# Dot-product interactions of 32 embedding fields: look-ups of eight fields by one-hot products in the first quarter, sums spread over four engines, new order of work

### What does this kernel compute?

```python
e = jnp.stack([tbl_0[ids[:, 0]], ..., tbl_31[ids[:, 31]]], axis=1)   # 512 x 32 x 64, f32
idx_i, idx_j = np.triu_indices(32, k=1)                              # 496 pairs
left = jnp.einsum('bpd,pde->bpe', e[:, idx_i, :], W)                 # W: 496 x 64 x 64
z = jnp.sum(left * e[:, idx_j, :], axis=-1)                          # 512 x 496
h = jnp.concatenate([z, dense_ctx], axis=1)                          # 512 x 512
h = jnp.maximum(h @ W_top1 + b_top1, 0.0)                            # 512
h = jnp.maximum(h @ W_top2 + b_top2, 0.0)                            # 256
y = h @ W_top3                                                       # 512 x 1
```

### What does the change do?

Field order: the eight listed fields become the last eight of the field order (the tables and the pair weights are laid out to match on the host). For the first quarter they are not gathered: their tables are loaded whole (125 partitions, 8 rows on each), the ids are broadcast, DVE makes one-hot matrices by comparison, and PE multiplies table by one-hot matrix, which gives the transposed rows directly. Because row groups need their other fields in rows form, the eight fields are only the multiplied side (`xt`) of row groups in that quarter.

Every group may be of any kind, set in each quarter by a letter in `ORDER`: C summed by PE, A by ACT, D by DVE, P by Pool (halving additions). Over all quarters there are 54 C, 56 A, 9 D and 9 P; before there were 64, 48, 16 and 0. All sums share one layout of `z`: row sums are added into the PSUM tile `zsum` by a product with the identity (`fold`), and one step moves `zsum` to `z`. Row buffers go from three to two; the order of gathers, of weight loads, of turns, reductions and layers is written out anew.

```diff
+HOT_FIELDS = [4, 6, 7, 14, 16, 18, 20, 24]
+FIELDS = [f for f in range(F) if f not in HOT_FIELDS] + HOT_FIELDS
+HOT_FROM = NP - len(HOT_FIELDS) // 2
+HOT_ROWS, HOT_PER = 1000, 8
+HOT_P = HOT_ROWS // HOT_PER
...
-    (COL, units(1, 0, None) + units(2, 0, 1)),
-    (COL, units(3, 0, 1, 2, None)),
-    (ROW, units(4, 0, 1, 2, 3)),
...
+    units(1, 0, None) + units(2, 0, 1),
+    units(3, 0, 1, 2, None),
+    units(14, 0, 1, 2, 3),
+    units(15, 0, 1, 2, 3),
+    units(4, 0, 1, 2, 3),
+    units(5, 0, 1, 2, 3),
...
-DVE_ROWS = [3, 6, 10, 15]
-ACT_ROWS = [i for i in range(NROW) if i not in DVE_ROWS]
...
-BATCH = 4
+ORDER = [
+    "h14 t1 t0 2A h15 t4 t2 t3 4A h12 h13 t6 24A t5 30C t7 31C 7A 27A t8 0C t9 8C 10C t10 9C t11 5A 11A 15A 18D "
+    "6C 13C r4 s18 28A 12D 14A 20A 29C 16C 3C 26C r4 s12 25A 19C +t12-15 22A 23C 21A 17C 1C r4 +t4-7",
+    "10C 4A 24A 7A 30C 2A 8C r4 f0 z0 5A 27A t8-11 25A 26C t0-3 19C 13C 11A 6C 17C r4 15A 18C 23C 22A 14A 29C 0C "
+    "r4 28A 31C 9C 16D 1C 20A 12C r4 s16 +t0-3 21A +t12-15 3C +t4-7",
+    "2A 25A 10C 1C 0C r4 7A t8-11 26C 31C 28A 21A r1 f1 16P 5A 22A 15A 29C z1 13C 20A 30C r4 19C 24A 23P 4A 17C "
+    "a0.1 18D 3D s18 a0.2 11A 9C 27A 8C r4 s3 +t8-11 6C +t12-15 12D 14A s12",
+    "a0.3 t4-7 31C 27A 17C a0.0 7A 4A 3P 6C r4 25A 5A 18P 2A r1 f2 9D 11A 29D s9 z2 14A b0 22A 24A a1.3 16P t0-3 "
+    "26P a1.0 20A 19C a1.2 28A 21A c0 23P 15A 1C a1.1 12P 0C 13P 8C b1 10D s29 30C r4 s10 c1",
+    "r4 f3 z3 a2.0 a2.1 a2.2 a2.3 b2 c2",
+]
...
+GOES = {way: [at for at in MAINS if WAY[at] == way] for way in "CADP"}
+COLS_TO = [sum(p <= part for p, _ in GOES["C"]) for part in range(PARTS)]
+NACT = len(GOES["A"]) // PARTS
+ACT_GROUPS = [g for part, g in GOES["A"] if part == 0]
...
+GATHERS = [[0, 1, 2, 3, 4, 5, 6, 7, 8, 9, 10, 11], [1, 5, 13, 12, 2, 15, 4, 14, 6, 7, 3, 0, 8, 10, 11, 9], [0, 1, 2, 3, 12,
+           13, 14, 15, 4, 5, 6, 7, 8, 9, 10, 11], [8, 9, 10, 11, 12, 13, 14, 15, 4, 5, 6, 7, 0, 1, 2, 3]]
...
+FIRST = ACT_GROUPS + [g for g in range(NG) if g not in ACT_GROUPS + INSIDE][:16 - NACT]
+SECOND = [g for g in range(NG) if g not in FIRST]
+PLACE = {g: (c, q) for c, gs in enumerate([FIRST, SECOND]) for q, g in enumerate(gs)}
+NZ = 4
+
+
+def z_place(g, half, i, o):
+    c, q = PLACE[g]
+    return 32 * (2 * (i % 2) + half) + 2 * q + o, 2 * c + i // 2
...
 ACT_BUFS = 6
 DVE_BUFS = 2
-ROW_BUFS = 3
+POOL_BUFS = 2
+ROW_BUFS = 2
 
...
+        hot = prod_col[:HOT_P].rearrange("p c h u b -> p (c h u b)").rearrange("p (f k b) -> p f k b", k=HOT_PER, b=PB)
+        hot_tables = [t[:HOT_P, i, :].rearrange("p (k d) -> p k d", d=D) for t in (z, w1) for i in range(NZ)]
+        hot_ids = prod_dve[:HOT_P].rearrange("p c e d -> p (c e d)")[:, :len(HOT_FIELDS) * PB].rearrange(
+            "p (f b) -> p f b", b=PB).bitcast(I32)
...
+            sp.dma_start(hot_ids, a["hot_ids"].rearrange("f b -> (f b)").unsqueeze(0).to_broadcast([HOT_P, len(HOT_FIELDS) * PB]
+                         ).rearrange("p (f b) -> p f b", b=PB)).then_inc(hot_ids_loaded, 16)
+            for i, f in enumerate(HOT_FIELDS):
+                sp.dma_start(hot_tables[i], a[f"tbl_{f}"].rearrange("(p k) d -> p k d", k=HOT_PER)
+                             ).then_inc(tables_loaded[i // 2], 16)
+            for k, g in enumerate(W_ORDER):
+                if k >= 10:
+                    sp.wait_ge(rows_loaded[0][GATHERS[0][min((k - 10) // 2 + 1, HOT_FROM - 1)]], 32)
...
+            sp.wait_ge(left_taken, max(SLOT[item] for item in SEQ if item[0] == "hot") + 1)
...
-                    pool.wait_ge(left_taken, SLOT["main", part - ROW_BUFS, NG - 1] + 1)
-                for n in range(NP):
+                    pool.wait_ge(left_taken, max(SLOT["main", part - ROW_BUFS, g] for g in range(NG)) + 1)
+                for n in GATHERS[part]:
                     for h in range(2):
-                        f = 2 * n + h
+                        f = FIELDS[2 * n + h]
                         pool.indirect_dma_start(
                             out=rows[:, part % ROW_BUFS, n, h, :], out_offset=None,
                             in_=a[f"tbl_{f}"],
                             in_offset=bass.IndirectOffsetOnAxis(ap=ids[:, part, f:f + 1].bitcast(U32), axis=0),
                         ).then_inc(rows_loaded[part % ROW_BUFS][n], 16)
+            if GOES["P"]:
+                pool.wait_ge(sums_zero, 1)
+            halved = 0
+            for i, (part, g) in enumerate(GOES["P"]):
+                if part >= 2:
+                    pool.wait_ge(folded, part - 1)
+                pool.wait_ge(left_taken, SLOT["main", part, g] + 1)
+                prod = prod_pool[:, i % POOL_BUFS, :, :]
+                width = D // 2
+                while width > 1:
+                    pool.tensor_tensor(prod[:, :, :width], prod[:, :, :width], prod[:, :, width:2 * width], ALU.add
+                                       ).then_inc(pool_halved, 1)
+                    halved += 1
+                    pool.wait_ge(pool_halved, halved)
+                    width //= 2
+                last = prod.rearrange("p (h u o) d -> p h u o d", h=2, o=2)
+                pool.tensor_tensor(sums_of(part, g), last[:, :, :, :, 0], last[:, :, :, :, 1], ALU.add
+                                   ).then_inc(pool_summed, 1)
...
+            dve.memset(sums[:], 0.0).then_inc(sums_zero, 1)
+            dve.wait_ge(row_no_ready, 1)
+            dve.wait_ge(hot_ids_loaded, 16)
+            for i in range(len(HOT_FIELDS)):
+                dve.tensor_tensor(hot[:, i, :, :], hot_ids[:, i, :].unsqueeze(1).to_broadcast([HOT_P, HOT_PER, PB]),
+                                  row_no[:].unsqueeze(2).to_broadcast([HOT_P, HOT_PER, PB]), ALU.is_equal
+                                  ).then_inc(hot_made, 1)
+
+            def take_hot(item):
+                _, part, n = item
+                dve.tensor_copy(xt[:, part, n, :], slot(item)[:, :PB]).then_inc(left_taken, 1)
...
-            def take_sums(item):
-                _, part = item
-                dve.tensor_copy(z[:, ZC:, cols(part)], slot(item)[:, :ZR * PB].rearrange("p (c b) -> p c b", b=PB)
-                                ).then_inc(left_taken, 1)
...
-                dve.wait_ge(reduce_done, NCOL * (part + 1))
-                dve.tensor_tensor(z[:, :ZC, cols(part)], zsum[:, :ZC * PB].rearrange("p (c b) -> p c b", b=PB),
+                dve.wait_ge(folded, part + 1)
+                dve.tensor_copy(z[:, :2, cols(part)], zsum[:, :2 * PB].rearrange("p (c b) -> p c b", b=PB))
+                dve.tensor_tensor(z[:, 2:, cols(part)], zsum[:, 2 * PB:].rearrange("p (c b) -> p c b", b=PB),
                                   dense[:, :, cols(part)], ALU.add).then_inc(z_done, 1)
...
+            def look_up(item):
+                _, part, n = item
+                i = 2 * (n - HOT_FROM)
+                pe.wait_ge(tables_loaded[n - HOT_FROM], 32)
+                pe.wait_ge(hot_made, i + 2)
+                for k in range(HOT_PER):
+                    for h in range(2):
+                        mm = pe.matmul(slot(item)[D * h:D * h + D, :PB], hot_tables[i + h][:, k, :], hot[:, i + h, k, :],
+                                       start=(k == 0), stop=(k == HOT_PER - 1), tile_position=(0, D * h))
+                mm.then_inc(left_done, 1)
...
-            def turn_sums(item):
-                _, part = item
+            def fold(part):
                 pe.wait_ge(act_summed, part + 1)
-                pe.wait_ge(dve_summed, NDVE * (part + 1))
-                for c in range(ZR):
-                    mm = pe.transpose(slot(item)[:, PB * c:PB * c + PB], sums[:, part % 2, P * c:P * c + P], ident[:])
-                mm.then_inc(left_done, 1)
+                if count("D", part):
+                    pe.wait_ge(dve_summed, count("D", part))
+                if count("P", part):
+                    pe.wait_ge(pool_summed, count("P", part))
+                for k in FOLDED[part]:
+                    mm = pe.matmul(zsum[:, PB * k:PB * k + PB], sums[:, part % 2, P * k:P * k + P], ident[:],
+                                   start=False, stop=(k == FOLDED[part][-1]))
+                mm.then_inc(folded, 1)
...
```

More of the change, by code:

```diff
@@ L51 @@
[L51 to L64, removed]
@@ new lines @@
+    units(15, 4, 5, 6, 7),
+    units(8, 0, 1, 2, 3),
+    units(8, 4, 5, 6, 7),
+    units(9, 0, 1, 2, 3),
+    units(9, 4, 5, 6, 7),
+    units(10, 0, 1, 2, 3),
+    units(9, 8, None) + units(10, 8, 9),
+    units(10, 4, 5, 6, 7),
+    units(11, 8, 9, 10, None),
+    units(11, 0, 1, 2, 3),
+    units(11, 4, 5, 6, 7),
+    units(14, 8, 9, 10, 11),
+    units(15, 8, 9, 10, 11),
+    units(12, 0, 1, 2, 3),
+    units(12, 4, 5, 6, 7),
+    units(12, 8, 9, 10, 11),
+    units(13, 0, 1, 2, 3),
+    units(13, 4, 5, 6, 7),
@@ L69 @@
+    units(13, 8, 9, 10, 11),
+    units(13, 12, None) + units(14, 12, 13),
+    units(15, 12, 13, 14, None),
 ]
 NG = len(GROUPS)
[L71 to L75, removed]
-DVE_ROWS = [3, 6, 10, 15]
-ACT_ROWS = [i for i in range(NROW) if i not in DVE_ROWS]
```

(186 more changed lines are left out.)

104 lines of the change are left out of this document (42 added, 62 removed).

### What did one profiled run look like?

The page is one execution under the profiler, slowest core; times in us unless marked ns, Lnnn a source line. Parts: engine busy times, 40 slices in busy tenths (PEclk is TensorE's granted clock), DMA queues, the critical chain, the costliest instruction groups (busy, mean ns, idle before and its releaser), DMA issues.

```text
span 235.3 us, 6349 instructions
## 1 busy us (share of the span) xinstructions
PE 207.6 (88%) x2020; PEld 130.1 (55%) x2020; DVE 189.8 (81%) x251; ACT 162.5 (69%) x1541; POOL 121.6 (52%) x134
## 2 busy tenths in 40 slices
PE   0157698999999899999998999999999999999985
PEld 0034255664466456644655667665864566447874
DVE  1032458999999999999999987879699999999432
ACT  2000790949899799599979974758946994999600
POOL 4777777777777777777777777775000000000000
PEclk9999999999999999999999999999999999999999
DMA  5377997811111011111111111111000000000000
GB/s 150 98 247 246 310 312 247 296 33 27 24 32 31 24 31 28 30 24 28 32 25 31 30 26 26 31 28 27 0 3 2 0 3 6 0 3 1 3 0 0
DMA packets 10022, 14.66 MB, mean 62 GB/s; under 512 B 3571, under 2 KB 3574, under 8 KB 9862
## 3 DMA queue, kind: packets, MB, share of 16 engines
q1 hardware_dynamic: 5894, 10.07, 12.7%
q0 software_dynamic: 4096, 4.20, 9.0%
HBM read 14.26 MB, written 0.00 MB: 61 GB/s over the span
## 4 chain that ended last, share of the span: by engine, by line
PE 48%; DVE 30%; issue 17%; DMA 2%; POOL 2%; DVEq 0%
PE left L408 14%; PE left L418 13%; DVE prod_col L319 10%; PE zsum L430 10%; DVE prod_act L302 9%; PE left L452 7%; PE left L463 3%; DVE prod_col L315 3%; DVE prod_dve L302 3%; DVE sums L351 2%; POOL rows L252 2%; DMA rows<-tbl_dram,ids 1%; DVE xt L284 1%; DMA ids<-ids_dram 1%; PE left L399 1%
## 5 line engine op out<-in xcount | busy, mean ns | idle before, releaser
L267 ACT ACTIVATE prod_act<-prod_act 128x64 f32<-128x64 f32 x768 | 158.6, 459 | 58.3 <-DVE prod_act L302 57.9
L267 ACT ACTIVATION_READ_ACCUMULATOR prod_act<-prod_act 128x1 f32 x768 | 154.0, 374 | 0.0
L252 POOL DMA_INDIRECT rows<-tbl_dram,ids x128 | 120.9, 945 | 40.4 <-issue 38.4
L418 PEld LDWEIGHTS left<-xt,w 64*128 64x128 f32 x1024 | 66.2, 196 | 32.3 <-DVE prod_col L319 10.9
L408 PE MATMUL left<-w,xt 64*128 64x512 f32 x256 | 72.5, 658 | 7.0 <-DVE xt L284 3.5
L319 DVE TENSOR_TENSOR prod_col<-left,xt 128x1024 f32<-128x1024 f32 (+3 forms) x80 | 70.7, 896 | 7.0 <-PE left L418 7.0
L418 PE MATMUL left<-xt,w 64*128 64x128 f32 x1024 | 73.0, 288 | 3.8 <-DVE xt L284 1.9
L302 DVE TENSOR_TENSOR prod_act<-left,rows 128x1024 f32<-128x1024 f32 x48 | 57.3, 1217 | 9.7 <-PE left L408 9.1
L408 PEld LDWEIGHTS left<-w,xt 64*128 64x128 f32 x256 | 20.8, 193 | 28.3 <-DVE prod_act L302 8.9
L430 PE MATMUL zsum<-prod_col,selector 128*32 128x256 f32 x512 | 31.0, 382 | 0.0
L399 PE MATMUL left<-ident,rows 128*128 128x128 f32 x64 | 14.4, 318 | 12.1 <-DMA rows<-tbl_dram,ids 11.9
(11 more groups left out here) (20 smaller groups left out, 16.6 us busy)
## 6 DMA issues: line engine op xcount, KB each, us to landing
w<-pair_w_dram SPq DMA_DIRECT2D x32, 256.0 KB, 3.3
rows<-tbl_dram,ids POOLq DMA_INDIRECT x128, 2.5
w<-w_top_dram SPq DMA_DIRECT2D x1, 1024.0 KB
w<-w_top_dram SPq DMA_DIRECT2D x1, 512.0 KB
dense<-dense_t_dram SPq DMA_DIRECT2D x16, 2.0 KB
ids<-ids_dram SPq DMA_DIRECT2D x1, 64.0 KB, 2.2
out_dram<-y SPq DMA_DIRECT2D x2, 0.5 KB
w<-w_top_dram SPq DMA_DIRECT2D x1, 1.0 KB
```

Of the source, the lines that this page charges most:

```text
L252: pool.indirect_dma_start(out=rows[:, part % ROW_BUFS, n, h, :], out_offset=None, in_=a[f"tbl_{f}"], in_offset=bass.IndirectOffsetOnAxis(a ...
L267: op = act.activation(p, p, ACT.Copy, accum_out=acc[:, 16 * j + e:16 * j + e + 1])
L418: mm = pe.matmul(slot(item)[:, col:col + PB], w[own, g, i, :], xt[own, part % 2, moving_of(unit, half), :], start=True, stop=True)
```

### How fast was the old version?

| | before |
|---|---|
| median time | 235.59 us |
| profiled execution, its own time | 237.09 us |
| span | 235.3 us |
| PE busy | 207.6 us (88%) |
| DVE busy | 189.8 us (81%) |
| ACT busy | 162.5 us (69%) |
| POOL busy | 121.6 us (52%) |
| DMA | 14.66 MB, mean 62 GB/s |
| chain that ended last | PE 48%, DVE 30%, issue 17%, DMA 2%, POOL 2% |

### Faster or slower?

Run time went up by 1.8%.

The changed kernel takes 239.77 us (median of 8 runs, 239.01 to 241.46) against 235.54 us before (8 runs, 235.19 to 237.01): ratio 1.0183, 95% interval 1.0149 to 1.0217. It is 4.2 us slower, where 222 us were forecast. A ratio compares only runs within 1.5% of a kernel's fastest, which leaves out five of the ten runs with all fields gathered and no others.

A forecast was written before the change was run, and what follows sets the result against it. From about 40 us on TensorE and VectorE together were taken to bound the kernel, before that the gathers. The sum was 235.6 - 10 - 4.8 - 2 + 3 = 222 us, range 214 to 231.

The forecast's parts named there:

- the first quarter to end about 10 us earlier: First quarter: 8 of 32 gathers go, about 10 us of issue, and PE does look-ups while otherwise idle; 10 us saved.
- 15 us in which PE was idle: First 24 us: PE is busy for 8.87 us, so some 15 us are empty and can take most look-up work.
- 3 us for table loads and look-ups that stay exposed: Start: 2 MB of table loads precede the weights and 2 to 3 us of PE look-ups stay exposed; adds 3 us.
- that is idle then: First quarter: eight comparisons of 1,024 columns, about 1.2 us each, fall on an idle VectorE.
- The look-ups' own time: First quarter on PE: 64 matmuls take 17 us at the slow rate if halves overlap, some 9 us at the fast.
- The selector products: PE, after the first quarter: column groups go from 64 to 54, taking 4.8 us of selector products away.
- The end: End of kernel: a transpose and copy go and the second layer stack moves ahead of the last fold; perhaps 2 us saved.
- little slack left: ACT: 8 more groups of about 3.4 us each, so it needs some 190 us and has little slack.
- The way to a slower kernel: Slow look-ups without overlap (over 30 us of PE) and two row buffers delaying the last two quarters: about 240 us; slower 0.06.

### Why was the prediction wrong?

**The main cause: the tables were loaded over 125 partitions.** The issue of the eight loads of 250 KB held the load queue until 14.2 us, with a DMA share of 0.50 and 143 GB/s from 8 to 16 us. PE, whose first work is a look-up, stood for 21.9 us; the first pair weight landed at 29.2 us, and ScalarE (ACT) got its first group at 32.7 us. With the tables padded to 128 partitions and nothing else changed, the loads were issued by 6.2 us, the DMA moved 376 GB/s from 8 to 16 us, and the kernel took 226.68 us instead of 239.77. That is 13.1 us, more than the whole loss of 4.2 us. The two profiled executions differ by 11.9 us: 9.0 us were won by ACT's last sums (215.1 instead of 224.1), all of it in the first quarter, and 2.9 us behind them, where the first top layer took 3.81 us instead of 6.58. With 126 partitions the loads were issued by 6.0 us and the kernel took 229.76 us, so the break lies between 125 and 126. What makes this difference was not shown.

**The step that failed: "the first quarter to end about 10 us earlier".** The forecast put the look-ups into 15 us in which PE was idle, and charged 3 us for table loads and look-ups that stay exposed. It did not ask when the look-ups' inputs are there. The first quarter ended at 80.6 us instead of 73.8, 6.8 us later instead of 10 us earlier: this term was wrong by 17 us, nearly all of the 17.8 us between forecast and measurement. The kernel's order puts a look-up first on PE, so the rows that had been gathered meanwhile (twelve gathers were done on Pool by 21.6 us) could not be used before it.

**The saving was there, behind two costs.** With the tables on 128 partitions the first quarter ended at 72.1 us, 1.7 us before the old one. With the comparisons replaced by memsets as well it ended at 65.9 us, 7.9 us before the old one and near the forecast. Of the 6.2 us between these two, 1.4 us are a stretch at a lower granted clock (0.70 from 42.4 to 48 us), which two of the four runs, with a mean of 1.00, did not have. The forecast put the comparisons on a VectorE "that is idle then". That was true and still no proof that they are free: with 128 partitions four gathers took 1.91 to 1.97 us instead of 0.94 on Pool while they ran, and all later rows came 4 us late (the eighth gather began at 16.06 us, with memsets at 12.00). With memsets of the same size a gather took 0.94 us again. What it is in the comparison that slows the gather was not tried.

**The look-ups' own time was put right.** The forecast gave 9 to 17 us, and over 30 us as the way to a slower kernel. In the changed kernel the four look-ups took 10.9 us on PE (3.68, 3.50, and 3.71 for the last two).

**The later quarters went about as forecast.** The selector products fell by 4.4 us (4.8 forecast), and the last three quarters of ACT sums took 139.6 us instead of 145.6. ACT was busy without a gap there (46.1 us of 46.5 in a quarter), and the chain names it with 71%. Still it did not set the pace: with a quarter of ACT's summing left out from the second quarter on, PE's last selector products ended at 222.4 us instead of 222.7. PE was as full (46.5, 46.5 and 45.2 us of 46.5) and VectorE nearly (44.4, 44.4 and 41.7). That they set the pace, as the forecast says, is likely but was not tried by relieving either. A chain through an engine without gaps says that it had no slack, not that relief would help.

**The end gained nothing.** 2 us were forecast; from ACT's last sums to the end it took 14.2 us instead of 13.8. PE waited 1.9 us for ACT's sums, and behind that gap the first layer took 6.58 us instead of 3.81, with a mean granted clock of 0.76 from 225 us on. With a quarter of ACT's sums left out both went, and the kernel took 235.86 us. The forecast saw that ACT would have "little slack left", and gave it no price.

**The way to a slower kernel that the forecast named did not happen.** It wanted slow look-ups and waits for gathers in the last two quarters. The look-ups took 10.9 us and not over 30; Pool waited 4.4 and 5.3 us for row buffers, and PE had no wait for rows behind 60 us. The chance of 0.06 for slower was too small for a sum whose largest term rested on the arrival of 2 MB.

**The change without the look-ups is worth little.** With all fields gathered again and the new order kept, the median of ten runs was 236.65 us, and that of the five nearest the fastest 234.54 us, 0.9943 of before. The gain of the later quarters stood (140.0 us for three quarters of ACT sums), but the first quarter ended at 78.8 us. Some 2 us of that, by estimate, are a stretch at a lower granted clock (0.50 from 48.7 to 53 us) in the profiled execution; how much is due to the order in which this kernel gathers was not tried.

### What carries over to other kernels?

When work is moved into idle time at the start, ask first when its inputs land, and what is queued behind them. Look at the partition count of each large load: here the issue of eight loads of 250 KB took a third of the time once 125 partitions became 126 or 128, for 0.02 or 0.06 MB more of 17 in all. Work on an idle engine isn't free either if it slows another engine that is on the path, as the comparisons slowed the gathers (1.97 us instead of 0.94). And an engine with no gap in the chain has to be relieved in an experiment before it is called the limit.

### What was not expected of the hardware?

- The issue of eight loads of 250 KB took SyncE 12.5 us with 125 partitions, 4.1 us with 126 and 4.4 us with 128.
- VectorE comparisons with two inputs in SBUF raised a gather's time on Pool from 0.94 to 1.97 us; VectorE memsets of the same size left it at 0.94 us. The comparisons took 1.22 us each, as long as VectorE's products of the same size beside gathers of 0.94 us, so VectorE was not slowed visibly.
- PE's granted clock had a mean of 0.76 from 225 us on in the changed kernel: it was 0.50 from 226 to 232 us, and 1.00 from 216 to 225. The same 32 products of the first layer took 6.58, 5.98 and 5.23 us behind gaps of 1.87 or 1.88 and 0.94 us (changed kernel, no comparisons, 126 partitions). Behind slightly shorter gaps it went either way: 5.41 us behind 1.28 and 0.94 us with all fields gathered, 3.81 us behind 1.31 and 0.94 us with tables on 128 partitions. Why is open.
